# Deformable convolution and detail layer on one core: the offset convolution's place among the taps, ACT's order, and the shift's pass

**Profiler page.** One profiled execution on the slowest core, in us unless ns is written; L12 is line 12 of the kernel. 1 busy time (PEld: TensorE's weight loads), 2 busy tenths in 40 slices (PEclk: granted clock), 3 DMA queues, 4 the chain that ended last, 5 costly groups with the idle time before them and its releaser, 6 DMA issues.

```text
span 4117.0 us, 48341 instructions
## 1 busy us (share of the span) xinstructions
PE 3647.5 (89%) x15780; PEld 2493.5 (61%) x15780; DVE 2948.3 (72%) x7820; ACT 1916.0 (47%) x4220; POOL 2438.5 (59%) x1804
## 2 busy tenths in 40 slices
PE   6999999998999999999999989999999999999820
PEld 4666666666666666666666666666666666665510
DVE  4776777777777777777777777777777777777652
ACT  2454454545454545454545444545454444444332
POOL 2776766666665666656566666666666565656200
PEclk9999999999999999999999999999999999999865
DMA  4888888787877887878787878778878787878579
GB/s 169 304 306 289 287 295 283 268 277 264 278 268 268 286 291 252 289 265 283 259 290 265 279 267 274 273 267 285 294 251 288 259 278 243 294 255 294 213 292 414
DMA packets 348907, 1137.96 MB, mean 276 GB/s; under 512 B 36976, under 2 KB 108272, under 8 KB 348528
## 3 DMA queue, kind: packets, MB, share of 16 engines
q0 software_dynamic: 254464, 924.96, 65.2%
q1 hardware_dynamic: 94192, 209.91, 13.6%
HBM read 1057.65 MB, written 77.07 MB: 276 GB/s over the span
## 4 chain that ended last, share of the span: by engine, by line
PE 64%; DVE 23%; DMA 6%; ACT 3%; issue 2%; POOL 1%; SPq 0%; DVEq 0%; ACTq 0%
PE bank L926 24%; PE bank L961 24%; DVE comb L530 15%; PE bank L950 7%; PE bank L988 5%; PE bank L998 4%; ACT z_s L762 2%; DMA slots<-in_table,idx 2%; DVE x1r L548 1%; POOL slots L368 1%; DVE st_m L554 1%; DVE win_l L457 1%; DMA result<-slots 1%; ACT comb L776 1%; DMA result<-x1r 1%
## 5 line engine op out<-in xcount | busy, mean ns | idle before, releaser
L368 POOL DMA_INDIRECT slots<-in_table,idx x1792 | 2430.7, 1356 | 1406.0 <-DVE comb L530 892.0
L530 DVE SCALAR_TENSOR_TENSOR comb<-slots,wts,comb 128x256 f32<-128x256 f32 (+1 forms) x5376 | 2167.9, 477 | 514.0 <-ACT comb L776 504.0
L961 PE MATMUL bank<-samp,w_def 128*128 128x448 f32 x4032 | 1672.9, 557 | 150.5 <-DVE x1r L548 150.5
L961 PEld LDWEIGHTS bank<-samp,w_def 128*128 128x128 f32 x4032 | 771.7, 195 | 788.3 <-issue 580.2
L776 ACT ACTIVATE comb<-slots,wts 128x256 f32<-128x256 f32 (+1 forms) x1792 | 818.4, 508 | 588.8 <-DMA slots<-in_table,idx 581.5
L791 ACT ACTIVATE samp<-bank,nrm_n 128x448 f32<-128x448 f32 (+1 forms) x1008 | 582.3, 605 | 859.3 <-PE bank L950 857.7
L926 PE MATMUL bank<-win_h,w_zh 128*128 128x480 f32 x1568 | 651.1, 415 | 11.5 <-DVE slots L613 6.2
L950 PEld LDWEIGHTS bank<-ident,comb 128*128 128x128 f32 x3584 | 434.6, 147 | 280.2 <-DVE comb L530 141.6
L926 PE MATMUL bank<-win_h,w_zl 128*128 128x480 f32 x1568 | 603.0, 385 | 0.0
L926 PE MATMUL bank<-win_l,w_zh 128*128 128x480 f32 x1568 | 601.6, 384 | 0.0
L950 PE MATMUL bank<-ident,comb 128*128 128x128 f32 x3584 | 507.0, 284 | 88.7 <-DVE comb L530 88.6
(11 more groups left out here) (128 smaller groups left out, 1600.0 us busy)
## 6 DMA issues: line engine op xcount, KB each, us to landing
slots<-in_table,idx POOLq DMA_INDIRECT x1792, 6.3
xres<-in_x SPq DMA_DIRECT2D x56, 448.0 KB, 7.9
x_d<-x1r SPq DMA_DIRECT2D x56, 448.0 KB, 8.7
y_d<-ybuf SPq DMA_DIRECT2D x112, 224.0 KB, 5.7
ahead<-in_x SPq DMA_DIRECT2D x49, 448.0 KB, 4.6
raw<-in_x SPq DMA_DIRECT2D x40, 448.0 KB, 5.9
slots<-y_d SPq DMA_DIRECT2D x15, 784.0 KB, 7.6
slots<-x_d SPq DMA_DIRECT2D x10, 784.0 KB, 9.1
```

The source lines that it names most:

```text
L368: pool.indirect_dma_start(slots[0:rows, t % SLOTS, :, :].rearrange("p a c -> p (a c)"), None, table.rearrange("e a c -> e (a c)"), bass.In ...
L530: ins = v.scalar_tensor_tensor(comb[0:rows, t % COMBS, :], slots[0:rows, t % SLOTS, corner, :], wts[0:rows, s % RING, corner // 2, corner ...
L961: ins = t.matmul(out_ps[(2 * s + m) % 3][:, 0:GP], w_def[:, c, k, m * P:(m + 1) * P], samp[:, n % 3, c, :], start=(k == 0 and c == 0), sto ...
```

**Timings so far.**

- median of 3 runs: 4119.88 us
- the profiled execution, its time: 4118.84 us
- its span: 4117.0 us
- mean granted TensorE clock: 0.948
- PE busy: 3647.5 us (89%)
- DVE busy: 2948.3 us (72%)
- POOL busy: 2438.5 us (59%)
- ACT busy: 1916.0 us (47%)
- DMA, share of 16 engines (two main queues): 65.2% + 13.6%

**Task.**

```python
def layer0(x):                       # K = 9 taps, per pixel
    v = group_norm(x)                # 32 groups
    off = conv1x1(depthwise7x7(v))   # 18 channels
    msk = conv1x1(depthwise7x7(v))   # 9 channels
    sampled = bilinear(v, base + off) * msk       # 4 corners, zero outside the image
    return x + einsum("bckhw,ock->bohw", sampled, weight) + bias

def layer1(x):
    v = group_norm(x)
    y = conv1x1(concat(v, up(cH(v)), up(cV(v)), up(cD(v))))
    return x + relu(batch_norm(y) * gamma + beta)
```

**Change tried.** Convolution: a group's seven z_rows steps stood before the taps' products of k = 3 to 8 and after that of k = 8; they now stand after the product of k = 1 and before those of k = 2 to 7. The window of group s + 3 is moved on at k = 7 of group s, behind copy_z of s + 2, and normalised at k = 6; it was one step of work at k = 1 for group s + 2. DVE's subtraction for it (split) goes between the combines of taps 0 and 1 of the next group, and its input is loaded a group earlier.

ACT: copy_samples of tap k stands ahead of products of tap k + 2, and the window, z, cover and layer 1's copies behind those products.

Shift: add_shift's operands become float32r (F32R), the number format that the convolution's operands have. The nine rows stand three times at partitions 0, 32 and 64 (KV = 73 rows). ACT copies all of them out of PSUM, and DVE subtracts the rounded part from one copy of each operand (split_cover, split_shift), so that high by high, low by high and high by low are summed in one product. The nine-row operands are written three times by DVE. The buffers v_main and v_tail are no longer a ring of three, and low_v and high_v share the places of above and cell_r.

```diff
         xres = sb("xres", [P, CH, GP])
         x1r = sb("x1r", [P, X1S, CH, GP])
         w_sum = sb("w_sum", [P, 3, C])
-        t_wide = sb("t_wide", [P, 3, K])
-        w_shift = sb("w_shift", [P, 2, C])
-        v_s = sb("v_s", [P, GP])
+        t_wide = sb("t_wide", [P, 3, 3 * 32])
+        w_shift = sb("w_shift", [P, 2, C], F32R)
+        v_s = sb("v_s", [P, GP], F32R)
         st_n = sb("st_n", [P, CH, NG, 6])
         st_m = sb("st_m", [P, CH, NG, 6])
...
             for i in range(3):
                 sp.dma_start(l1_tmp[:, i * CH * C:(i + 1) * CH * C].rearrange("p (m o) -> p m o", m=CH),
                              wl1[1 + i].rearrange("(m p) o -> p m o", p=P)).then_inc(l1_loaded, 16)
+            load_raw(2)
             load_residual(0)
             load_ahead(0)
             for s in range(G):
-                if s + LAG < G:
-                    load_raw(s + LAG)
+                if s + LAG + 1 < G:
+                    load_raw(s + LAG + 1)
                 for n, _ in ahead_in(s):
                     if n + 1 < len(AHEAD):
                         load_ahead(n + 1)
...
                 dve.wait_ge(t_spread, b + 1)
                 if b >= 1:
                     dve.wait_ge(shift_mm, b)
-                v.tensor_scalar(t_wide[:].rearrange("p a k -> p (a k)"), mask[:].rearrange("p a k -> p (a k)"),
-                                off_ps[:, T4:T4 + 1], None, ALU.mult).then_inc(t_masked, 1)
+                for i in range(3):
+                    last = v.tensor_scalar(t_wide[:, :, 32 * i:32 * i + K], mask[:], off_ps[:, T4:T4 + 1], None, ALU.mult)
+                last.then_inc(t_masked, 1)
+
+            def split_shift(b):
+
+                dve.wait_ge(shift_copied, b + 1)
+                v.tensor_tensor(w_shift[64:KV, b % 2, :], y_ps[64:KV, 0:C], w_shift[64:KV, b % 2, :].bitcast(F32),
+                                ALU.subtract).then_inc(shift_split, 1)
+
+            def split_cover(s):
+
+                dve.wait_ge(v_copied, s + 1)
+                v.tensor_tensor(v_s[32:32 + K, :], v_ps[32:32 + K, 0:GP], v_s[32:32 + K, :].bitcast(F32), ALU.subtract)\
+                    .then_inc(v_split, 1)
             def split(f):
...
                 dve.wait_ge(idx_chain, at + 13)
                 v.tensor_tensor(cover[:], both_v[:, 0], both_v[:, 1], ALU.mult).then_inc(idx_chain, 1)
                 dve.wait_ge(idx_chain, at + 14)
-                v.tensor_tensor(v_main[:, r], cover[:, 0:MAIN], pos[:, 2, 0:MAIN], ALU.mult)
-                v.tensor_tensor(v_tail[0:TAIL, r, 0:K:2], cover[0:TAIL, MAIN:TILES], pos[0:TAIL, 2, MAIN:TILES], ALU.mult)
-                v.tensor_tensor(v_tail[TAIL:P, r, 1:K:2], cover[TAIL:P, MAIN:TILES - 1], pos[TAIL:P, 2, MAIN:TILES - 1],
-                                ALU.mult).then_inc(idx_chain, 1)
+                if f >= 1:
+                    dve.wait_ge(v_turned, f)
+                for i in range(3):
+                    v.tensor_tensor(v_main[:, :, 32 * i:32 * i + K], cover[:, 0:MAIN].rearrange("p (t k) -> p t k", t=FULL),
+                                    pos[:, 2, 0:MAIN].rearrange("p (t k) -> p t k", t=FULL), ALU.mult)
+                for half, first, n in ((slice(0, TAIL), 0, PAIRS), (slice(TAIL, P), 1, PAIRS - 1)):
+                    for i in range(3):
+                        last = v.tensor_tensor(v_tail[half, 32 * i + first:32 * i + K:2], cover[half, MAIN:MAIN + n],
+                                               pos[half, 2, MAIN:MAIN + n], ALU.mult)
+                last.then_inc(idx_chain, 1)
                 dve.wait_ge(idx_chain, at + 15)
                 dve.sem_inc(v_ready, 1)
...
             cells(0)
             weights(0)
+            split_shift(0)
             split(1)
             combine(0, 0)
+            split(2)
             combine(0, 1)
             for s in range(G):
                 for k in range(2, K):
...
                     if k == 2:
                         if s >= 1:
                             finish_x1(s - 1)
-                        if s + LAG < G:
-                            split(s + LAG)
+                        split_cover(s)
+                        if s % NG == 5 and s // NG + 1 < B:
+                            split_shift(s // NG + 1)
                         if s >= 1:
                             x1_statistics(s - 1)
                         if s >= NG and s % NG == 0:
...
                             look_ahead(n, q)
                 if s + 1 < G:
                     combine(s + 1, 0)
+                    if s + LAG + 1 < G:
+                        split(s + LAG + 1)
                     combine(s + 1, 1)
             finish_x1(G - 1)
             x1_statistics(G - 1)
...
                 act.wait_ge(chain, value)
                 a.activation(q[:, 7, :], q[:, 6, :], ACT.Sqrt, bias=eps_s[:, 0:1], scale=-1.0).then_inc(std, 1)
-            def window(f):
+            def normalise_raw(f):
                 b, j = divmod(f, NG)
                 first, rows, at = window_rows(j)
...
                     last = a.activation(raw[:, f % 2, m, 0:rows, :], raw[:, f % 2, m, 0:rows, :], ACT.Identity,
                                         bias=q[:, 5, m:m + 1], scale=q[:, 4, m:m + 1])
                 last.then_inc(raw_normed, 1)
+
+            def move_window(f):
+
+                first, rows, at = window_rows(f % NG)
+                j = f % NG
                 if f >= 1:
                     act.wait_ge(z_ready, f)
                     act.wait_ge(split_done, f)
...
                 act.wait_ge(v_turned, s + 1)
                 if s >= 1:
                     act.wait_ge(tap_done, K * s)
-                a.copy(v_s[0:K, :], v_ps[0:K, 0:GP]).then_inc(v_copied, 1)
+                a.copy(v_s[0:KV, :], v_ps[0:KV, 0:GP]).then_inc(v_copied, 1)
             def copy_shift(b):
                 act.wait_ge(shift_mm, b + 1)
                 if b >= 2:
                     act.wait_ge(tap_done, K * NG * (b - 1))
-                a.copy(w_shift[0:K, b % 2, :], y_ps[0:K, 0:C]).then_inc(shift_copied, 1)
+                a.copy(w_shift[0:KV, b % 2, :], y_ps[0:KV, 0:C]).then_inc(shift_copied, 1)
             act.wait_ge(cleared, 1)
             deviation(nrm_n[:, 0], n_chain, N_CHAIN, n_std)
             act.wait_ge(consts_loaded, 15 * 16)
-            window(0)
+            normalise_raw(0)
+            move_window(0)
             for i in range(3):
                 act.wait_ge(group_sums, i + 1)
                 a.copy(w_sum[:, i, :], samp_ps[i % 2][:, 0:C]).then_inc(sums_copied, 1)
             copy_z(0)
             copy_shift(0)
-            window(1)
+            normalise_raw(1)
+            move_window(1)
             products(0, 0)
+            products(0, 1)
             copy_z(1)
+            normalise_raw(2)
+            move_window(2)
             for s in range(G):
+                bound = s >= NG and s % NG == 0
                 for k in range(K):
-                    if k + 1 < K:
-                        products(s, k + 1)
+                    copy_samples(s, k)
+                    if k + 2 < K:
+                        products(s, k + 2)
                     elif s + 1 < G:
-                        products(s + 1, 0)
-                    if k == 1 and s + LAG < G:
-                        window(s + LAG)
-                    copy_samples(s, k)
-                    if k == 1:
+                        products(s + 1, k + 2 - K)
+                    if k == 0:
                         copy_cover(s)
-                        if s % NG == 5 and s // NG + 1 < B:
-                            copy_shift(s // NG + 1)
+                    if k == 1 and s % NG == 5 and s // NG + 1 < B:
+                        copy_shift(s // NG + 1)
                     if s >= NG:
-                        bound = s % NG == 0
                         if bound and k == 4:
                             deviation(nrm_m, m_chain, M_CHAIN * (s // NG), m_std)
                         if k == (6 if bound else 2):
                             normalise(s - NG)
-                        if k == (8 if bound else 5):
+                        if k == (8 if bound else 5 if s % NG == 4 else 4):
                             copy_u(s - NG)
                     if s % NG == 4 and s // NG + 1 < B and k == 4:
                         deviation(nrm_n[:, (s // NG + 1) % 2], n_chain, N_CHAIN * (s // NG + 2), n_std)
-                    if k == K - 1 and s + LAG < G:
+                    if k == 6 and s + LAG + 1 < G:
+                        normalise_raw(s + LAG + 1)
+                    if k == 7 and s + LAG < G:
                         copy_z(s + LAG)
+                        if s + LAG + 1 < G:
+                            move_window(s + LAG + 1)
             deviation(nrm_m, m_chain, M_CHAIN * B, m_std)
             for h in range(G - NG, G):
                 normalise(h)
...
                 if s is not None and s > NG:
                     pe.wait_ge(y_ready, 2 * (s - NG - 1))
                 for i in range(3):
```

(42 more changed lines are left out.)

**Effect.** Run time went down by 3.1%.

The changed kernel takes 3991.08 us (median of 4 runs, 3983.39 to 3997.87) against 4119.12 us for the kernel before on the same chip: a ratio of 0.9691, 95% interval 0.9671 to 0.9711. It is faster by 128 us, where 232 were forecast, and lies above the forecast range.

What follows compares the result with a forecast made beforehand. The prediction took the kernel as bound by TensorE, with one hole per group of rows. It summed 185 + 67 - 20 = 232 us, so 4120 - 232 = 3888 us, 8 in 10 between 3835 and 3965.

Steps and rivals of the forecast that it cites:

- The hole, TensorE's idle time once a group, shrinks from 4.3 to about 1 us, which gives 185 us: TensorE's idle time before taps' products and sample transposes: ending the convolution one tap earlier saves 56 x 3.3 = 185 us.
- The shift's product, in one float32r pass instead of fp32, saves 67 us: On TensorE, the shift's two fp32 products cost 1.67 us a group, in one pass 0.44: 56 x 1.2 = 67 us.
- DVE pays 20 us for the shift's extra instructions, the rest being hidden: On DVE, some nine short instructions, about 2 us a group, mostly hidden as DVE is 72% busy; 20 us charged.
- A slower kernel, if ACT's block of z and window copies in step 7 delays the samples' copy: ACT's copies at tap 7 add 5 us to the old hole: 213 us more, 4333 us; chance of slower 0.07.

**Why the prediction was wrong in size.**

**The main cause.** The change moved two of the convolution's steps out of step 8, the last of a group on TensorE (step k transposes tap k's samples and multiplies tap k - 1's), and with them the work that had covered another wait: DVE, which runs its instructions in the order of the program, stands idle up to 5.88 us for layer 1's second product on TensorE (issued in step 7) before it may combine the next group's tap 0. Behind that product TensorE now has 4.0 us of work, where it had 9.1 before, and DVE needs 6.1 us, so TensorE stops for 2.29 us in 34 of the 56 groups; behind 21 of these stops the clock fell to half. With that one product issued 6.3 us earlier the changed kernel took 3834 us instead of 3991, with 111 us less idle time and 52 us less busy time on TensorE; issued later still, 4203 us, with the stop 3.88 us longer because DVE's wait was 3.89 us longer. The earlier product in the kernel before changed nothing (ratio 0.9995, 0.9986 to 1.0005): the wait was there, but covered. So the newly exposed wait cost 157 us of the gain.

**The hole, TensorE's idle time once a group, shrinks from 4.3 to about 1 us, which gives 185 us.** This is the step that failed. The old hole did shrink: TensorE's waits for DVE's x1r before the taps' products fell from 150.5 to 62.3 us, those before tap 3's transposes from 75 to 32 us, and the z copies left the chain. But the new stop before tap 0's transposes took their place, and over groups 9 to 53 the idle time fell only from 4.15 to 3.81 us a group. The forecast counted what stands between the convolution's end and the next tap, and put at nothing what the two convolution steps in step 8 had covered on DVE. With the product moved too, idle time is 1.34 us a group, near the 1 us that was forecast.

**A term that was missing: the clock.** With the product moved and the shift's part left out, the kernel took 3826 us, 294 less than the kernel before. In the profiled executions TensorE's idle time fell by 184 us, close to the 185 forecast for the hole; the other 111 us are less busy time, for the same number of products, at a mean granted clock of 0.968 against 0.948. The sum had no term for this.

**The shift's product, in one float32r pass instead of fp32, saves 67 us.** Nearly right on TensorE, wrong for the time. The pass takes 0.49 us from start to start instead of 1.51 where the clock is full, about 1.0 us a group against the 1.2 forecast. But TensorE then waits for DVE's x1r and comb: without the shift's part the new order took 3979 us (with it 3991), and with the earlier product 3826 (with it 3834), differences within or near the spread of the runs, and not in its favour. The same hole's time was counted twice, once as idle time to be removed and once as work to be shortened in front of it.

**DVE pays 20 us for the shift's extra instructions, the rest being hidden.** DVE's busy time rose by 62 us through the shift's part (2966.9 without it, 3029.1 with it), 1.1 us a group where 2 were estimated. But in the old order it was not hidden. Part of it, split_cover's 0.62 us a group, lies between x1r and the next group's cells. In the old order the shift's part alone made the kernel slower by 83 us (4200.5 us): TensorE waited 110 us longer for DVE's comb and x1r, 43 of them right behind the shortened product, and its busy time fell by only 23 us at a lower mean clock (0.939 against 0.948). How much of the 83 us is split_cover's (35 us by its length) and how much the clock's stays open.

**A slower kernel, if ACT's block of z and window copies in step 7 delays the samples' copy.** It happens, but seldom: the transposes wait for ACT's samp in 12 groups, 31.7 us in all. In one of these, at 1299.63 us, ACT had first waited 5.64 us for a gather.

**Where the 128 us came from.** The new order alone took 3979 us, all of the gain. Of its 2.30 us a group (68.76 to 66.46, groups 9 to 53) 1.25 are less idle time (4.15 to 2.90). The other 1.05 fit the higher mean clock in these groups, 0.987 against 0.971; this share is worked out, not isolated.

**What to carry to other kernels.**

Before work is moved from one place to another, list what it covers where it stands now, on every engine that waits there: an idle time that costs nothing, here 220 us on DVE, becomes the limit once the cover is gone. A wait inside an in-order engine holds everything behind it, so the place of its producer in the other engine's order is worth as much as the move itself. Shortening work just in front of a wait gained nothing here; count a hole once.

**What the runs showed of the hardware.**

In this kernel a short stop on TensorE can cost more than its length. Stretches of the changed kernel around one stop of 2.29 us (stretch, length, busy time and count of PE, PEld, DVE, ACT and POOL, granted clock, DMA share, GB/s):

```profile
1626.00:1628.30 2.30, 0.02 (x1) 0.00 (x0) 2.30 (x7) 0.00 (x0) 1.99 (x2) 1.00 0.45 92
1628.40:1629.10 0.70, 0.70 (x7) 0.70 (x8) 0.70 (x1) 0.04 (x1) 0.70 (x1) 1.00 1.04 427
1629.30:1631.50 2.20, 2.20 (x5) 1.33 (x5) 2.20 (x6) 2.20 (x7) 1.90 (x2) 0.50 0.44 63
1632.60:1634.00 1.40, 1.40 (x5) 0.66 (x5) 1.40 (x5) 0.51 (x1) 1.40 (x1) 1.00 0.08 32
```

The clock is at 1.00 (2.4 GHz) in the stop and just behind it, falls to 0.50 (1.2 GHz) here only after work has resumed, and is back at 1.00 by 1632.6. The tap's eight products in it took 4.42 us, against 3.17 us for the tap before: 1.25 us on top of the 2.29. Not every stop is followed by such a fall: behind 21 of the 34 stops of 2.3 us tap 8's products took 3.48 to 4.87 us, behind the other 13 the 3.17 us of the full clock. In two of the 21 the clock had already fallen 0.3 us before work resumed. With the stops gone, by the earlier product, the mean granted clock rose from 0.957 to 0.965. The Trainium skill's page "TensorE: Matmul & The Clock Gate", "Part 1: The HAM clock gate", lists two states in its table, 1.2 and 2.4 GHz. The rows agree, 0.50 and 1.00.

The Trainium skill's page "Perfetto Trace Analysis", under Tensor Engine Instruction, says that DVE works strictly in order. The 9.77 us for which DVE stood idle in the kernel with the later product, with tap 0's combine behind them, agree with that.
